# An attention step on TensorE: Q and value products issued ahead of the scores of two steps later

## What was changed

The block of Q products and value products is moved ahead of the block of scores in PE's loop; the wait for the exponential stays first.

```diff
                 pe.wait_ge(s_exp, u + 1)
+                m = n + 5
+                if m < NIT:
+                    if 1 <= kp <= 4:
+                        q_part(m, 2 * kp - 2, 2 * kp)
+                    elif 5 <= kp <= 12:
+                        q_part(m, kp + 3, kp + 4)
+                if kp == 0 and n > 0:
+                    pe.wait_ge(s_avev, n)
+                values(u)
                 if u + 2 < NIT * STEPS:
                     if (u + 2) % STEPS == 0:
                         pe.wait_ge(s_qev, (u + 2) // STEPS + 1)
...
                     scores(u + 2)
-                m = n + 5
-                if m < NIT:
-                    if 1 <= kp <= 4:
-                        q_part(m, 2 * kp - 2, 2 * kp)
-                    elif 5 <= kp <= 12:
-                        q_part(m, kp + 3, kp + 4)
-                if kp == 0 and n > 0:
-                    pe.wait_ge(s_avev, n)
-                values(u)
```

## The program it belongs to

```python
h = _layernorm(x) * (1 + ca) + sa
q = h @ wq.T; k = h @ wk.T; v = h @ wv.T            # 16, 8 and 8 heads of 128
k = jnp.repeat(k, 2, axis=1); v = jnp.repeat(v, 2, axis=1)
attn = jnp.einsum('bhqd,bhkd->bhqk', q, k) / sqrt(128)
attn = jax.nn.softmax(attn, axis=-1)
out = jnp.einsum('bhqk,bhkd->bhqd', attn, v)
x = x + ga * (out.reshape(b, s, 2048) @ wo.T)
...                                                 # norm, router, 8 experts, projection, norm
```

## Baseline

| what | value |
|---|---|
| time, median of 3 runs (lowest to highest) | 2633.89 us (2631.86 to 2634.27) |
| time of the profiled execution, beside its span | 2642.14 us, 2640.6 us |
| PE busy over the span | 2331.7 us (88%) |
| ACT busy over the span | 933.6 us (35%) |
| exponentials, line 1075 | 512, mean 1113 ns |
| score products, line 478 | 1024, mean 382 ns |
| value products, line 488 | 4096, mean 221 ns |
| Q products, line 453 | 512, mean 387 ns |
| PE waiting for DVE's copy of the value sums (line 791), 709 to 1329 us | 8.2 us in 19 waits |
| ACT busy and granted TensorE clock, 1100 to 1200 us | 89.56 us (83 exponentials), 1.00 |
| ACT busy and granted TensorE clock, 720 to 1000 us | 233.20 us (215 exponentials), 0.98 |

### Profiler output for the unedited kernel

One profiled execution on the slowest core, in us unless ns is written; L12 is line 12 of the kernel. 1 busy time (PEld: TensorE's weight loads), 2 busy tenths in 40 slices (PEclk: granted clock), 3 DMA queues, 4 the chain that ended last, 5 costly groups with the idle time before them and its releaser, 6 DMA issues.

```text
span 2640.6 us, 39463 instructions; the slowest of 8 cores (2602.6 to 2640.6 us)
## 1 busy us (share of the span) xinstructions
PE 2331.7 (88%) x15140; PEld 1229.5 (47%) x15140; DVE 916.9 (35%) x1602; ACT 933.6 (35%) x1242; POOL 112.0 (4%) x227
## 2 busy tenths in 40 slices
PE   0228999999898999999978779999999999999997
PEld 0113444444465666666634334444444444444443
DVE  1440344440254554542115511232232333232334
ACT  0001222221298788898942321111111111111121
POOL 1110000000000000000000000000000000000000
PEclk9999999999999999999989979999999999999999
DMA  8995233312547564530723255554454434443224
GB/s 146 206 190 105 74 130 101 99 53 74 153 139 240 173 205 157 188 105 34 129 65 128 83 110 96 82 94 80 80 94 79 76 65 80 96 73 65 47 68 156
DMA packets 99047, 291.59 MB, mean 110 GB/s; under 512 B 34736, under 2 KB 51376, under 8 KB 78256
## 3 DMA queue, kind: packets, MB, share of 16 engines
q0 software_dynamic: 33936, 117.49, 26.5%
q1 hardware_dynamic: 46112, 146.16, 16.6%
q10 hardware_dynamic: 18816, 25.43, 2.6%
HBM read 372.69 MB, written 33.83 MB: 154 GB/s over the span
## 4 chain that ended last, share of the span: by engine, by line
PE 81%; DMA 8%; DVE 3%; ACT 2%; issue 2%; another core or an unknown queue 1%; SPq 1%; POOL 0%; DVEq 0%; ACTq 0%; POOLq 0%
PE p L692 34%; PE ps L570 8%; PE ps L578 8%; PE p L488 7%; PE ps L478 7%; PE ps L668 4%; PE p L453 4%; DMA wmf<-wmod 3%; DMA wm_bf<-wmod 2%; PE ps L707 2%; DMA xin<-xb 2%; PE p L707 2%; PE p L433 1%; ACT h L1087 1%
## 5 line engine op out<-in xcount | busy, mean ns | idle before, releaser
L692 PE MATMUL p<-h,webf 128*128 128x512 bf16 x4096 | 901.7, 384 | 7.9 <-DVE wbc L819 7.9
L692 PEld LDWEIGHTS p<-h,webf 128*128 128x128 bf16 x4096 | 404.0, 99 | 504.0 <-issue 32.1
L1075 ACT ACTIVATE pt<-ps,bias_g 128x1024 bf16<-128x1024 f32 x512 | 552.8, 1113 | 83.4 <-PE ps L478 82.2
L1101 ACT ACTIVATE silu_r<-p,befm 128x512 bf16<-128x512 f32 x256 | 162.1, 684 | 762.2 <-PE p L692 762.2
L974 DVE TENSOR_TENSOR tmp_bf<-silu_r,wbc 128x512 bf16<-128x512 bf16 x224 | 155.0, 692 | 539.4 <-ACT silu_r L1101 527.8
L488 PEld LDWEIGHTS p<-vg,pt 128*128 128x128 bf16 x4096 | 275.2, 98 | 138.4 <-issue 26.1
L488 PE MATMUL p<-vg,pt 128*128 128x129 bf16 x4096 | 319.2, 221 | 9.1 <-DVE avs L791 8.6
L478 PE MATMUL ps<-qu,kg 128*128 128x512 bf16 x1024 | 307.7, 382 | 5.7 <-ACT pt L1075 4.5
L570 PE MATMUL ps<-hring,wk 128*128 128x512 bf16 x768 | 171.3, 379 | 0.0
L453 PE MATMUL p<-hown,wq 128*128 128x512 bf16 x512 | 167.8, 387 | 1.8 <-DVE qmx L766 1.8
L578 PE MATMUL ps<-wv,hring 128*128 128x512 bf16 x768 | 169.2, 379 | 0.0
(11 more groups left out here) (157 smaller groups left out, 1483.4 us busy)
## 6 DMA issues: line engine op xcount, KB each, us to landing
wmf<-wmod SPq DMA_DIRECT2D x64, 1024.0 KB, 7.6
webf<-expert_w POOLq DMA_DIRECT2D x128, 512.0 KB, 5.2
xin<-xb SPq DMA_DIRECT2D x32, 1024.0 KB, 8.5
wm_bf<-wmod POOLq DMA_DIRECT2D x32, 512.0 KB, 17.6
vs<-vst ACTq DMA_DIRECT2D x16, 528.0 KB, 6.7
ks<-kst ACTq DMA_DIRECT2D x64, 128.0 KB, 1.9
wq<-wq_h POOLq DMA_DIRECT2D x16, 512.0 KB, 7.2
wo<-wo_h POOLq DMA_DIRECT2D x8, 1024.0 KB, 30.7
```

What stands on the lines that cost most here:

```text
L692: ins = pe.matmul(P[ic % 2 * 2 + tb][:, :], webf[:, n % 4, dc, :], h2[:, dc, tb * 512:(tb + 1) * 512], start=(dc == 0), stop=(dc == DC - 1))
L1075: a.activation(pt[:, u % 3, :], PS[:, u % 2 * 2:(u % 2 + 1) * 2, :], AF.Exp, bias=bias_g[:, gg % 2:gg % 2 + 1], scale=float(1.0 / np.sqrt( ...
L1101: a.activation(silu_r[:, tb, :], P[ic % 2 * 2 + tb][:, :], AF.Silu, bias=befm[:, e % 2, ic:ic + 1]).then_inc(s_si, 1)
```

## Timing with the edit

The changed kernel takes 2710.77 us (median; 2709.2 at the least) against 2633.89 us: 77 us more, ratio 1.03 with a 95% interval of 1.0287 to 1.0313. The profiled execution took 2714.22 us. (Executions in which one die ran at a lower clock are left out of every ratio here and of the medians of the experiments.)

A forecast was written before the change was run, and what follows sets the result against it. The prediction took the two-step loop between PE and ACT, lengthened by value products and Q, to bound every attention step: 79 us lost in tiles less some 16 us of soaked-up DVE waits, 63 us, giving 2697 us, range 2674 to 2718.

The forecast's parts named there:

- the mechanism and the steps: Attention stage, PE-ACT loop: value products and Q ahead of scores make steps 1.23, 1.34, 1.45 us for none, one, two Q products.
- The strongest way to no loss: Exponential always done when PE comes, loop never binds, 8.2 us of eviction waits go: 2626 us; chance of faster 0.03.
- the loop already set the pace before: Attention steps without Q, before the change: the 2.01 us PE-ACT loop for two steps gives the 1.01 us between exponentials.
- the sum: Attention stage: 79 us lost by tiles, less some 16 us of PE's waits for DVE soaked up, leaves 63 us.
- the loss: Attention tiles: 64 us over 27 tiles with Q plus 15 us over five without, 79 us.
- The extras of a tile: Transposes, norms and eviction wait in a query tile with Q, some 0.8 us, were to hide in the slower loop.
- the credit: Attention stage: of 21.6 us in which PE waited for DVE, held up by late weight loads, some 16 are soaked up.

## Review

### Why the prediction was right, and where its sum was off

**The main cause.** The change made the kernel 77 us slower because the 0.45 us of value products now stand inside the loop exponential, scores, next exponential, in which the two pairs of score banks leave only two steps of slack. In the steps read from each run, a step took about the longer of PE's own work and half of that loop. With the value products in it the loop is 2.45 us without Q and 2.67 with one Q product, 1.23 and 1.34 us a step, against 1.01 and 1.10 before, and with two Q products 1.45 against 1.32. With the value products moved alone the stage became 50.6 us longer, with Q moved alone 3.4, with both 75.7: the parts do not add up, since Q's move costs only once the loop binds. And with the changed order kept but the exponential shortened by 0.43 us, the time fell back from 2710.8 to 2637.0 us, where the kernel before takes 2634.0 and, with the exponential shortened alike, 2618.3: with a shorter exponential the same change of order costs 19 us.

**Right: the mechanism and the steps.** The prediction read the loop off the timeline as 2.01 us, added 0.45 us for the value products and 0.22 us for each Q product, and gave 1.23, 1.34 and 1.45 us a step for none, one and two Q products. The trace shows 1.23, 1.34 and 1.45. The strongest way to no loss, that the exponential is always done when PE comes to it, did not happen: PE waited for it 31.1 us on core 0.

**Not shown by the rows: that the loop already set the pace before.** The prediction said so of the steps without Q, since half of 2.01 us is their 1.01 us. But ACT by itself starts exponentials as close as 1.01 us: after the change a pair whose scores were both ready started that far apart (2.12 us for two of 1.11). The two limits coincide, and no run here separated them. For the sum it makes no difference, as the new loop lies above both.

**Off: the size, 63 us forecast where 77 came; two terms.** The sum was 79 us that the tiles lose, less 16 us of PE's waits for DVE that a slower PE soaks up. First, the loss. The extras of a tile, transposes, norms and the wait for the copy of the value sums, were all to hide in PE's new idle time. They did not hide whole: the wait for the copy went up on core 0 from 8.6 to 16.0 us, and a plain tile with Q lost 2.84 us (18.83 to 21.67) instead of 2.5, one without Q 3.37 (16.57 to 19.94) instead of 3.0; over the 32 tiles that is some 9 us. Second, the credit. The 21.6 us of waits had been read from the slowest core of one profiled execution, which at 2642.14 us was 8 us above the median. On that core they nearly vanished, to 1.4 us; but over the whole stage they ranged on the eight cores from 9.1 to 22.7 us, with that core the worst, and in the mean they fell from 13.8 us to 1.0, by 12.8 instead of 16. Together: 75.7 us net on the stage plus 12.8 us soaked up make 88.5 us of gross loss, where 79 had been summed. Nor did all of those waits stand behind late weight loads, as the prediction had it: about 6 us of them, five waits of 1.2 to 1.6 us, came on every core at the ends of tiles with the bias of the next group, and where these were looked at DVE had come from the bias straight to two sums of the stream, without waiting for a load. The range, 2674 to 2718, held the time.

**The price of the exponential, and the gap on PE.** The exponential takes 1113 ns over 1024 elements and 688 ns over 512, 425 ns less. The Trainium skill, "ScalarE: Activation LUTs", section "What ACT_TABLE_LOAD costs", gives an activation with a per-partition bias about 280 ns plus 0.833 ns an element. By the Trainium skill, as an estimate, 512 elements less save 427 ns: the two traces agree on the slope, and both times lie some 20 ns under that formula. The Trainium skill, "Perfetto Trace Analysis", section "Optimization Strategy", says that the same gap repeating on an engine that should be full can mean too few buffers in SBUF or PSUM. The trace agrees only in part: after the change PE waits 0.30 us for the exponential in every second step without Q, with two pairs of score banks, but with the same two pairs the order of before kept these steps at 1.01 us. That a third pair would close the gap was not tried.

### What to carry to other kernels

In a loop between two engines, draw the round trip of one buffer from its release to its next release, and divide it by the number of buffers: that is a floor on the step, beside each engine's own work. Where that floor is near the pace, the instruction that refills a buffer goes first behind the wait that frees it; work that the refill does not need goes behind it, even where the engine's total work is the same either way. To size such a loss, take idle time that may soak it up from all cores and not from the slowest, and do not let a wait hide in new slack without finding the place where it falls.

### What the runs showed of the hardware

Short, regular waits of PE did not lower its clock. Busy time and granted clock from 800 to 900 us, core 0, before and then after (PE, PE's weight loads, DVE, ACT and POOL busy, granted clock, DMA share, GB/s):

```profile
800.00:900.00 100.00, 88.76 (x861) 58.70 (x859) 52.93 (x80) 81.57 (x75) 1.59 (x3) 0.96 0.64 208
```

```profile
800.00:900.00 100.00, 91.61 (x840) 52.25 (x840) 46.20 (x69) 80.22 (x73) 1.06 (x2) 1.00 0.59 201
```

Before, the granted clock was 0.96 in the mean of this stretch, between the levels of 2.4 GHz and 1.2 GHz; after, with many waits of a few tenths of a microsecond and none above 1.2 us, it was 1.00, the full 2.4 GHz. Before, PE stood still for 5.75 us for DVE, until 815.68; the granted clock ahead of that wait, behind it, and five microseconds later:

```profile
805.00:810.00 5.00, 4.93 (x52) 3.26 (x49) 3.97 (x2) 5.00 (x6) 0.53 (x1) 1.00 0.99 298
...
815.00:820.00 5.00, 4.32 (x27) 2.63 (x28) 2.22 (x10) 2.23 (x2) 0.00 (x0) 0.52 0.98 358
820.00:825.00 5.00, 5.00 (x50) 3.23 (x48) 3.23 (x3) 3.46 (x4) 0.00 (x0) 1.00 0.24 98
```

Behind the wait it was 0.52, close to the level of 1.2 GHz, and then 1.00 again.

ACT's exponentials overlap: each takes 1.11 us in the records, yet two whose scores are ready start 1.01 us apart. Core 0 after the change, two exponentials and the scores of the second:

```profile
1381.49 2.12 ACT L1075 ACTIVATE pt<-ps,bias_g 128x1024 bf16<-128x1024 f32 x2 [0.51 <-PE ps L478]
...
1381.57 0.59 PE L478 MATMUL ps<-qu,kg 128*128 128x512 bf16 x2
```

The scores end at 1382.16; the second exponential starts at 1382.50, 0.34 us later and 1.01 us behind the first.
